# Two score blocks of a set exponentiated as powers of two on GpSimd, and projection pieces placed by a forward clock

### Which function is being tuned?

```python
x = L0_attn_x                                   # (8, 4096, 1024), one batch element per core
xn = _layernorm(x, axis=-1)
# attention: 16 heads of 64
k_, q_, v_ = jnp.split(xn @ W_kqv.T, 3, axis=-1)
score = jnp.einsum('bhsd,bhnd->bhsn', q, k) / sqrt(1024) + slope[h] * (n - s)
attn = jax.nn.softmax(score, axis=-1)
s = jnp.einsum('bhsn,bhnd->bhsd', attn, v)
# gated network over the same xn: three cycles of a four-layer net
g = _silu(_L0_ffn_ref(xn, ...))
x = x + s * g
```

### Which lines change?

For 16 sets, each of the last two key blocks that are left of one head of a job, the scores go to bank 7 instead of a slot. VectorE scales them with log2(e) into one of four f32 buffers, GpSimd raises 2 to them into one of eight bf16 buffers, and TensorE multiplies them with the values near the end of the job. The planner takes a set aside only where its clock sees room in TensorE and a power that will be ready in time. The same clock places the projection pieces. The factors of the denominator columns for pairs 6 and 4 are copied by VectorE instead of GpSimd.

```diff
+CAP = {5: 3, 7: 2, 6: 2, 4: 2}
+US = {"pair": 0.11, "value": 0.0292, "V": 0.45, "K": 0.43, "Q": 0.43, "turn": 0.105, "seen": 0.28, "exp": 0.86, "exp0": 0.045,
+      "U": 0.62, "A": 0.37, "X": 0.62, "join": 0.85, "power": 14.0}
...
+def set_aside(p, count):
+    out = []
+    blocks = [(hh, nt) for hh in range(2) for nt in range(N0[2 * p + hh], NT)]
+    for k in range(count):
+        mine = [x for x in blocks if x[0] == 0]
+        other = [x for x in blocks if x[0] == 1]
+        take = (mine if len(mine) >= len(other) else other)[-2:]
+        out.append(take)
+        blocks = [x for x in blocks if x not in take]
...
+        if item[1][0] == "X":
+            x = item[1]
+            assert ("Q", x[1], x[2]) in self.uidx, x
+            assert all(u in self.uidx for cc in CH for u in self.k_units(x[1], cc)), x
+            self.aside_no[x] = len(self.aside_no)
+            self.bank7_before[x] = self.bank7
+            self.bank7 = x
+            self.pe.append(x)
+            self.dve.append(x)
+            self.gp.append(x)
+            return
...
+        self.job_groups_left -= 1
+        left = self.job_groups_left
+        if self.job_aside and left % SPACE == 1 and left < SPACE * len(self.job_aside):
+            self.av_queue.append((self.job_aside.pop(0), g))
...
+    def fill(self, item):
+        u = item[1]
+        if u[0] == "X":
+            self.wait_until("PE", self.bank7_at)
+            self.pe_work(2 * US["pair"], True)
+            self.bank7_at = self.dve_work(self.at["PE"] + US["seen"], US["X"])
+            self.at["POOL"] = max(self.at["POOL"], self.bank7_at) + US["power"]
+            self.made[u] = self.at["POOL"] + 0.15
+        else:
+            if item[2] == 0:
+                self.wait_until("PE", self.bank7_at)
+            self.pe_work(US[u[0]], False)
+            if item[2] == item[3] - 1:
+                self.bank7_at = self.dve_work(self.at["PE"] + US["seen"], US["U"])
+        self.emit(item)
+
+    def next_aside(self, jobs, upto):
+        if len(self.aside_no) - sum(1 for x in self.av_at if isinstance(x, tuple)) >= NPX:
+            return None
+        for k, (p, c, half) in enumerate(jobs[:upto]):
+            if (p, c, half) in self.not_aside:
+                continue
+            n = sum(1 for x in self.aside_no if x[1:4] == (p, c, half))
+            if n < CAP.get(p, 0):
+                ready = ("Q", p, c) in self.uidx and all(u in self.uidx for cc in CH for u in self.k_units(p, cc))
+                before = sum(len(self.half_groups(*j)) for j in jobs[:k])
+                size = len(self.half_groups(p, c, half, n + 1))
+                needed = self.at["ACT"] + (before + size - 2 - SPACE * (CAP[p] - 1 - n)) * (US["exp"] + US["exp0"])
+                power = max(self.at["POOL"], self.at["PE"] + 1.2) + US["power"]
+                if ready and power + 1.0 < needed:
+                    return ("U", ("X", p, c, half, n), 0, 1)
+                if not ready:
+                    return None
+        return None
+
...
-            want = max(len(todo) * (r + 1) // n, max(due[:r + 1]))
-            self.values(len(self.groups) - LAG, todo[done:want])
-            self.join_some(1)
-            done = max(done, want)
...
+            upto = len(self.groups) - LAG
+            behind = weight * scored - done
+            forced = sum(1 for i in range(done, len(todo)) if due[i] <= scored)
+            free = max(self.slot_at[self.turn % 3], self.slot_at[(self.turn + 1) % 3] - 2 * US["pair"], self.at["ACT"] - 0.6)
...
+            done += self.fills(todo, done, forced - emitted, behind - emitted, jobs_left(ahead), free, 3)
...
+    def fills(self, todo, done, forced, behind, jobs, free, most):
+        n = 0
+        for _ in range(most):
+            item = todo[done + n] if done + n < len(todo) else None
+            inside = item is not None and item[2] > 0
+            side = None if inside or len(self.groups) < self.ngl + 24 else self.next_aside(jobs, 3)
+            slack = free - self.at["PE"] + 0.0
+            if item is not None and n < forced:
+                pass
+            elif side and self.bank7_at < self.at["PE"] + 0.05 and slack > 2 * US["pair"] and (behind - n < 2.0 or item is None):
+                self.fill(side)
+                continue
+            elif item is None or behind - n < -1.0:
+                break
+            elif item[2] == 0 and self.bank7_at > self.at["PE"] + 0.05 and behind - n < 3.0:
+                break
+            elif slack < US[item[1][0]] and behind - n < 2.5:
+                break
+            self.fill(item)
+            n += 1
+        return n
...
+    XC = [at(f"XC{i}", [128, 512], F32, 175 + 2 * i) for i in range(NXC)]
+    PX = [at(f"PX{i}", [128, 512], BF16, 183 + i if i < 4 else 142.5 + i) for i in range(NPX)]
...
+        def power_of_two(x):
+            n = XNO[x]
+            GP.wait_ge(vX, n + 1)
+            if n >= NPX:
+                GP.wait_ge(tAV, P.av_at[x_names[n - NPX]] + 1)
+            GP.tensor_tensor(out=PX[n % NPX], in0=twos.to_broadcast([128, 512]), in1=XC[n % NXC],
+                             op=AOP.pow).then_inc(gX, 1)
...
-        for i, p in enumerate((1, 6, 0)):
-            GP.wait_ge(tS, P.ngl + 48 * (i + 1))
-            weights(p)
-        GP.wait_ge(tU, P.pair_units[5] + 1)
-        weights(4)
-        GP.wait_ge(tAV, P.pair_last[5] + 1)
-        denominators(6)
-        GP.wait_ge(tU, P.pair_units[7] + 1)
-        weights(2)
-        GP.wait_ge(tAV, P.pair_last[7] + 1)
-        denominators(4)
+        for op in P.gp:
+            if op[0] == "X":
+                power_of_two(op)
+            else:
+                p = op[1]
+                if p == 4:
+                    GP.wait_ge(tU, P.pair_units[5] + 1)
+                elif p == 2:
+                    GP.wait_ge(tU, P.pair_units[7] + 1)
+                else:
+                    GP.wait_ge(tS, P.ngl + 48 * ((1, 6, 0).index(p) + 1))
+                weights(p)
...
+        def aside_scores(x):
+            _, p, c, half, k = x
+            unit_out(TE, max(P.uidx[("Q", p, c)], max(P.uidx[u] for cc in CH for u in P.k_units(p, cc))))
+            if P.bank7_before[x][0] == "X":
+                TE.wait_ge(vX, XNO[P.bank7_before[x]] + 1)
+            else:
+                unit_out(TE, P.uidx[P.bank7_before[x]])
+            for b, (hh, nt) in enumerate(aside_blocks(x)):
+                i = TE.matmul(BANK[7][:, 256 * b:256 * (b + 1)], k_at(p, nt, nt + 1)[hh * 64:(hh + 1) * 64, :],
+                              q_at(p, c)[hh * 64:(hh + 1) * 64, half * 256:(half + 1) * 256],
+                              start=True, stop=True)
+            i.then_inc(tX, 1)
+
+        def aside_values(x):
+            p = x[1]
+            TE.wait_ge(gX, XNO[x] + 1)
+            for b, (hh, nt) in enumerate(aside_blocks(x)):
+                for j in range(2):
+                    i = TE.matmul(BANK[6][:, (2 * j + hh) * VW:(2 * j + hh + 1) * VW],
+                                  PX[XNO[x] % NPX][:, b * 256 + j * 128:b * 256 + (j + 1) * 128],
+                                  v_at(p, nt, nt + 1)[:, 0, hh, :], start=False, stop=False,
+                                  skip_group_check=True)
+            i.then_inc(tAV, 1)
...
-                TE.wait_ge(gWhl, whl_no[p] + 1)
+                if p in BEFORE:
+                    TE.wait_ge(vWhl, (6, 4).index(p) + 1)
+                else:
+                    TE.wait_ge(gWhl, whl_no[p] + 1)
...
-                VE.wait_ge(tAV, P.pair_last[BEFORE[p]] + 1)
+                VE.wait_ge(tAV, P.pair_av[BEFORE[p]])
+                if c == CH[0] and what == "K":
+                    VE.tensor_copy(
+                        out=v_at(p, N0P[p], NT)[:, :, :, 64:66],
+                        in_=WHL.rearrange("p (n h d) -> p n h d", n=NT, h=H)[:, N0P[p]:NT, 2 * p:2 * p + 2, :],
+                    ).then_inc(vWhl, 1)
...
+        def scaled_scores(x):
+            n = XNO[x]
+            VE.wait_ge(tX, n + 1)
+            if n >= NXC:
+                VE.wait_ge(gX, n - NXC + 1)
+            VE.tensor_scalar(out=XC[n % NXC], in0=BANK[7], scalar1=LOG2E / 32.0, scalar2=-MARGIN * LOG2E,
+                             op0=AOP.mult, op1=AOP.add).then_inc(vX, 1)
```

More of the change, by code:

```diff
@@ L33 @@
 ADDS = ((0, 0), (1, 1), (6, 2), (7, 3))
+NPX, NXC = 8, 4
+LOG2E = 1.0 / math.log(2.0)
 NXT, NXN, NPF, NPB, NST, NQL, NQR, NJN = 7, 8, 4, 6, 3, 3, 6, 3
 LAG = 5
+SPACE = 2
+CAP = {5: 3, 7: 2, 6: 2, 4: 2}
+US = {"pair": 0.11, "value": 0.0292, "V": 0.45, "K": 0.43, "Q": 0.43, "turn": 0.105, "seen": 0.28, "exp": 0.86, "exp0": 0.045,
+      "U": 0.62, "A": 0.37, "X": 0.62, "join": 0.85, "power": 14.0}
 NORM_ACT = 4
@@ L89, in split, with jobs_left @@
     return out
+def set_aside(p, count):
[7 more added lines that the diff above has]
+        blocks = [x for x in blocks if x not in take]
+    return blocks, out
+def jobs_left(ahead):
+    return list(ahead)
 class Plan:
@@ L98, in __init__ @@
         self.jobs, self.steps = [], []
```

(208 more changed lines are left out.)

### What did one profiled run look like?

How to read it: one execution, slowest core, us unless ns; L and a number is a source line. 1 busy time by engine, 2 the same in 40 slices (tenths; PEclk the granted TensorE clock), 3 DMA queues, 4 the chain that set the end, 5 groups by cost and what they waited for, 6 DMA issues and landing times.

```text
span 1504.0 us, 48421 instructions; the slowest of 8 cores (1470.6 to 1504.0 us)
## 1 busy us (share of the span) xinstructions
PE 1360.3 (90%) x17786; PEld 910.3 (61%) x17786; DVE 711.7 (47%) x1151; ACT 1326.9 (88%) x1970; POOL 302.7 (20%) x496
## 2 busy tenths in 40 slices
PE   4999999999999989699899999999999898988886
PEld 2656788888888866455565555555545555545453
DVE  5772375788888887312212133333233322234444
ACT  3786677889999986599999999999999999999996
POOL 3750053356565756200000000000000000000000
PEclk9887888889999999899999999999999999999998
DMA  8765000312323144221231022334221221113332
GB/s 241 211 131 91 30 1 16 99 58 71 100 62 109 58 134 109 101 76 42 65 65 51 23 72 72 87 95 117 81 65 44 65 65 44 44 44 93 98 87 64
DMA packets 127039, 119.68 MB, mean 80 GB/s; under 512 B 5472, under 2 KB 112224, under 8 KB 126560
## 3 DMA queue, kind: packets, MB, share of 16 engines
q1 hardware_dynamic: 124224, 105.45, 23.7%
q0 software_dynamic: 2592, 11.14, 4.6%
HBM read 92.06 MB, written 35.65 MB: 85 GB/s over the span
## 4 chain that ended last, share of the span: by engine, by line
PE 69%; ACT 14%; issue 9%; POOL 3%; DVE 2%; DMA 1%; DVEq 0%; ACTq 0%; SPq 0%; POOLq 0%
PE PS L1048 19%; PE PS L1064 14%; PE PS L1117 10%; PE PS L1027 10%; ACT PB L1233 10%; PE PS L1075 9%; PE PS L1019 3%; PE PS L1128 2%; PE PS L984 1%; ACT H L1289 1%; ACT H L1299 1%; ACT TY L1353 1%; ACT U L1260 1%; DVE AVS L1463 1%; ACT V L1255 1%
## 5 line engine op out<-in xcount | busy, mean ns | idle before, releaser
L1233 ACT ACTIVATE PB<-PS 128x1024 bf16<-128x1024 f32 (+2 forms) x960 | 844.6, 1126 | 24.4 <-PE PS L1048 24.0
L1048 PE MATMUL PS<-QR,KT 64*128 64x256 bf16 x3392 | 325.5, 273 | 49.4 <-ACT PB L1233 33.9
L1064 PEld LDWEIGHTS PS<-VB,PB 128*128 128x128 bf16 x6784 | 237.2, 97 | 93.5 <-issue 82.3
L1064 PE MATMUL PS<-VB,PB 128*128 128x66 bf16 x6784 | 285.3, 194 | 4.2 <-issue 3.8
L1048 PEld LDWEIGHTS PS<-QR,KT 64*128 64x128 bf16 x3392 | 124.4, 94 | 234.1 <-issue 208.5
L1027 PE MATMUL PS<-XB,WP 128*128 128x512 bf16 (+3 forms) x712 | 202.4, 376 | 12.1 <-DVE QR L1438 7.1
L1117 PE MATMUL PS<-H,W 128*128 128x256 bf16 x1536 | 194.5, 285 | 0.1
L1117 PEld LDWEIGHTS PS<-H,W 128*128 128x128 bf16 x1536 | 155.1, 102 | 24.8 <-issue 0.9
L1463 DVE COPY AVS<-PS 128x264 f32<-128x264 f32 x112 | 48.4, 432 | 241.2 <-PE PS L1064 241.2
L1278 ACT ACTIVATE H<-U,biases_s 128x256 bf16<-128x256 f32 x256 | 113.8, 517 | 6.5 <-DVE U L1576 4.5
L1289 ACT ACTIVATE H<-PS,biases_s 128x256 bf16<-128x256 f32 x192 | 80.6, 474 | 26.5 <-PE PS L1117 26.3
(11 more groups left out here) (139 smaller groups left out, 1738.2 us busy)
## 6 DMA issues: line engine op xcount, KB each, us to landing
XT<-x SPq DMA_DIRECT2D x32, 512.0 KB, 5.5
XF<-x SPq DMA_DIRECT2D x32, 512.0 KB, 4.7
g_s<-Y SPq DMA_DIRECT2D x32, 512.0 KB, 3.8
XJ<-x SPq DMA_DIRECT2D x64, 256.0 KB, 3.4
GJ<-g_s SPq DMA_DIRECT2D x64, 256.0 KB, 4.0
out<-SST SPq DMA_DIRECT2D x64, 256.0 KB, 2.3
WP<-wp POOLq DMA_DIRECT2D x7, 768.0 KB, 9.3
s_s<-SSTF SPq DMA_DIRECT2D x8, 256.0 KB, 5.1
```

The lines of the kernel that those rows point to most:

```text
L1048: i = TE.matmul(PS[:, 1024 * P.slot[g] + 256 * b:1024 * P.slot[g] + 256 * (b + 1)], k_at(p, nt, nt + 1)[hh * 64:(hh + 1) * 64, :], q[hh * ...
L1064: i = TE.matmul(BANK[6][:, (2 * j + hh) * VW:(2 * j + hh + 1) * VW], probs(g)[:, b * 256 + j * 128:b * 256 + (j + 1) * 128], v_at(p, nt, n ...
L1233: SE.activation(out=probs(g)[:, 256 * lo:256 * hi], in_=PS[:, 1024 * P.slot[g] + 256 * lo:1024 * P.slot[g] + 256 * hi], func=AF.Exp, bias= ...
```

### How long did it take before?

| | |
|---|---|
| time, median of 3 runs | 1479.89 us (1478.41 to 1482.04) |
| profiled execution, slowest core (7) | 1504.0 us |
| other cores in that execution | 1470.6 to 1497.3 us |
| core 0, granted clock | 1480.2 us, 0.984 of full speed |
| TensorE busy (core 7) | 1360.3 us, 90% |
| ScalarE busy | 1326.9 us, 88% |
| VectorE busy | 711.7 us, 47% |
| GpSimd busy | 302.7 us, 20% |

### Faster or slower?

Run time went up by 65.2%.

| | before | after |
|---|---|---|
| time, median | 1479.57 us | 2443.78 us (2442.36 to 2500.03) |
| ratio | | 1.6516, 95% interval 1.649 to 1.6543 |
| profiled execution, slowest core | 1504.0 us | 2441.4 us (core 0) |
| GpSimd busy | 302.7 us | 1617.8 us |
| ScalarE busy | 1326.9 us | 1318.3 us |

The kernel is 964.2 us slower.

The account below looks back on a forecast made before the run. The prediction took ScalarE to set the pace in the attention stretch, from about 650 us to the end. Its sum: 1479.9 - 7.0 (sets) - 3 (placement) + 1 (extra waits) = 1470.9, given as 1471.5 us, range 1463 to 1485.

Parts of the forecast that it names:

- None of that is on the path while the power is ready in time: Attention stretch: added VectorE passes, GpSimd's power and TensorE's products in another bank add no time if the power is ready.
- The slower outcome that the prediction named: Attention stretch: a power late by 2 us on average stops TensorE's scores and ScalarE, about 1503 us; slower had chance 0.14.
- So this is no clock problem: Attention stretch before the change: TensorE's granted clock is at the full 2.4 GHz for nearly all of it.
- The term for the sets: ScalarE's exponentials in the attention stretch: 16 sets of two blocks leave, 0.44 us each, 7.0 us off the path.
- The term for extra waits: TensorE in the attention stretch: its extra waits add 1 us to the time.
- the 6 of the forecast: Attention stretch: 7.0 us saved by the sets on ScalarE, less 1 us for TensorE's extra waits.
- The added passes on VectorE: One 128x512 pass per set, about 0.69 us, 11 us in all, off the path on an engine with free time.
- The term for the placement: Projection pieces moved to where the clock sees slack: win back 3 us of ScalarE's idle time ahead of its exponentials.

### Why was the prediction wrong?

The main cause: GpSimd's power of 128x512 takes 81.9 us, the plan counted on 14 us, and TensorE, which works through its queue in order, stood 960.0 us at the value products of 16 sets (two score blocks of one head each), while ScalarE stood 989.6 us for the scores behind them in that queue. With the power replaced by a product and all else kept, the kernel took 1454.0 us, 25.8 us less than before (ratio 0.983, interval 0.9813 to 0.9847), against 2443.8 us with the power.

The step that failed is "None of that is on the path while the power is ready in time": the sum of the prediction put the power on GpSimd at nothing. Its condition was taken from the planner's table (14 us), not from a row, although the prediction said that no row shows a power of this size. The trace of before had one of two columns: 703 ns, beside 195 ns for a product of the same shape. If the whole difference goes with the columns, that pair bounds the cost by column at 254 ns and the power of 512 columns at 130 us. With 2, 64, 256 and 512 columns the runs showed 0.70, 10.5, 41.1 and 81.9 us, a line of 0.32 us and 0.159 us per column through the last three.

The slower outcome that the prediction named, a late power that stops TensorE and with it ScalarE, had the right mechanism with the wrong size. It was priced at 2 us of lateness for each set, 32 us in all. It was 60 us for each (960.0 / 16), because a power of 82 us is nearly three times the first set's lead of 29 us, and because GpSimd works through its own queue in order too, so the 11 sets of the first of these pairs of heads (5), planned closer together than 82 us, hand their lateness on. The size follows from the order of the queues: a model that replays them gives 979 us of waiting for 82 us per power and 325 us for 41 us, where 960.0 and 314.9 us were measured, and none for 10.5 us. With the power taken of 256 of the 512 columns (41.1 us) the kernel took 1800.55 us, in one run, and of 64 columns (10.5 us) 1457.0 us.

"So this is no clock problem", said of TensorE's clock, held for the kernel before and not after. In the waits the granted clock is at the lower level, 1.2 GHz (0.50 of full speed), and it stays there for the first work that follows. From the run with the product to the run with the power the time grows by 989.8 us, and 960.0 of that is waiting; with half the columns it grows by 346.6 us, and 314.9 is waiting. The other 30 and 32 us (27 by the core that waits longest) are nearly the same for 16 waits of very different length, about 2 us per wait. The traces place them on ScalarE: it stood 989.6 and 345.6 us for scores, 30 and 31 us more than TensorE stood for the power, since after a wait the scores still have to be made. A restart at the low clock makes that longer: the score products take 281 ns in the mean with the power and 272 ns with the product. No run took the clock away, so how much of the 30 us is the clock stays open.

The term for the sets was too large: 7.0 us off ScalarE, counted by width alone (16 halves of 0.88 us). In the traces ScalarE's exponentials of the pairs keep it busy for 842.9 to 843.9 us on the eight cores without sets, and for 837.7 to 838.5 us with sets and a product in place of the power: 5.3 us less, with 959 instructions instead of 960. The term for extra waits, 1 us, was too small: ScalarE's idle time ahead of these exponentials is 2.9 to 3.5 us without sets and 5.5 to 6.9 us with them, some 2.6 us more. Together the stretch of these exponentials became 3.0 us shorter by the sets (844.3 to 845.9 us on the eight cores, against 846.7 to 848.0 us), where the prediction's terms give 6. The kernel times, 1454.0 us with sets and 1460.1 us without, are 6.1 us apart (3.0 us where the sets had a power of 64 columns, 1457.0 us); that the first of these differences is close to the 6 of the forecast is luck. The added passes on VectorE, 11.1 us of work, cost nothing that shows.

The term for the placement was far too small, 3 us where 19.7 us was measured without any sets (1460.1 us, ratio 0.987, interval 0.9851 to 0.9888; VectorE's copy of the denominator's columns is in it too). The prediction started from 17.7 us of idle time ahead of the exponentials and gave the planner's clock a sixth of it. On core 0 it won back 20.9 of 24.3 us, the larger figure being of the stretch from 600 us on, where the prediction had read from 660 us. The sum also has a slip: its terms give 1470.9 us, which does not round to 1471.5. Without the power's length it would still have missed, 1471.5 us against 1454.0, and that below its range.

### What carries over to other kernels?

Before a function moves to another engine, find its price per element on that engine in a trace. A tiny instance beside a cheaper operation of the same shape is enough for a bound: 508 ns more for two columns left room for up to 130 us for 512, so 14 us could not be trusted. A constant in a scheduler's table is an assumption like any other, and in ordered queues a wrong one is paid at each use: the same plan gave 1454 us with a short operation and 2444 us with a long one. Judge a bundled change by its parts: the placement, with one copy moved to VectorE, gave 19.7 us, and the sets, worth some 3 us at best, buried it under 960. And when two kernels are a few us apart, look where in the trace the difference lies before giving it to a term: here half of 6.1 us lay ahead of the part that was changed.

### What did the runs show of the hardware?

GpSimd's power costs 0.159 us per column of 128 partitions, from 64 to 256 columns as from 256 to 512, while a product with the same operands takes 1.04 us for 512 columns (and 0.60 us for 256). For 512 columns the power thus takes 79 times as long as the product. The Trainium skill, "GPSIMD Engine Reference", section 3.1, "Elementwise — side-by-side cycle accounting", gives a two-input elementwise instruction on this engine about 2.6 cycles per element; worked out with the 1.2 GHz of that page's section 1, "Specifications", 512 columns would be an estimated 1.1 us. The measured 1.04 us of the product agrees with it; the 81.9 us of the power is outside of it by far. ScalarE does an exponential of 128x1024 in 0.88 us of its time, so half of it is an estimated 0.44 us there (5.3 us less for 16 sets, or 0.33 us each, was measured), and 81.9 us on GpSimd.

TensorE's clock around the first wait, on core 0 of the kernel with the power (start and end of each stretch in us, then its length and the busy time of each engine, with the instructions in brackets; PEclk is the granted clock as a share of 2.4 GHz):

```profile
core 0: us, PE busy (x) PEld busy (x) DVE busy (x) ACT busy (x) POOL busy (x), PEclk, DMA share, GB/s
640.00:652.00 12.00, 11.36 (x200) 7.68 (x195) 1.82 (x3) 11.93 (x15) 12.00 (x1) 1.00 0.01 2
652.00:656.00 4.00, 0.56 (x12) 0.30 (x8) 0.00 (x0) 2.42 (x3) 4.00 (x1) 0.85 0.00 0
...
660.00:705.00 45.00, 0.00 (x0) 0.00 (x0) 0.00 (x0) 0.00 (x0) 45.00 (x1) 0.50 0.00 0
705.00:709.00 4.00, 3.36 (x23) 1.46 (x24) 1.29 (x3) 0.36 (x1) 4.00 (x2) 0.50 0.02 4
709.00:713.00 4.00, 4.00 (x70) 2.51 (x68) 2.29 (x5) 3.91 (x5) 4.00 (x1) 0.95 0.09 27
```

It goes from 2.4 to 1.2 GHz in the wait, is still at 1.2 GHz while TensorE makes its first 23 products from 705.6 us on, and is back before 713 us. The Trainium skill, "TensorE: Matmul & The Clock Gate", section "What's actually happening", calls these the cold and the warm state of that clock; the trace agrees with 0.50 in the wait and 1.00 before it.
